# Another order of calls on four engines in the first six steps of an image pipeline

**Trace summary.** The page is one execution under the profiler, slowest core; times in us unless marked ns, Lnnn a source line. Parts: engine busy times, 40 slices in busy tenths (PEclk is TensorE's granted clock), DMA queues, the critical chain, the costliest instruction groups (busy, mean ns, idle before and its releaser), DMA issues. The chain is left out here.

```text
span 1884.1 us, 64783 instructions
## 1 busy us (share of the span) xinstructions
PE 1650.8 (88%) x19502; PEld 1277.5 (68%) x19503; DVE 1456.5 (77%) x4070; ACT 1281.1 (68%) x2417; POOL 1352.6 (72%) x2419
## 2 busy tenths in 40 slices
PE   6489999999999999999999999998622799999998
PEld 5357666676766767666676766765412689999997
DVE  5578888888888888888888888887358566666664
ACT  2367777777777777777777777775324567777774
POOL 5547777777777777777877777774258677777775
PEclk9689999999999999999999999998655899999999
DMA  6222222223222222222223222220074221111110
GB/s 142 55 47 54 72 59 60 69 52 76 53 63 66 57 72 52 71 58 61 68 52 76 52 67 62 58 54 21 14 177 128 53 59 54 55 54 51 53 56 21
DMA packets 132746, 118.78 MB, mean 63 GB/s; under 512 B 11600, under 2 KB 126143, under 8 KB 132683
## 3 DMA queue, kind: packets, MB, share of 16 engines
q1 hardware_dynamic: 121067, 98.38, 21.8%
q0 software_dynamic: 11616, 19.61, 3.0%
HBM read 86.81 MB, written 35.59 MB: 65 GB/s over the span
## 5 line engine op out<-in xcount | busy, mean ns | idle before, releaser
L1038 DVE TENSOR_REDUCE mx<-ps 128x4 f32<-128x788 f32 x384 | 374.9, 976 | 32.1 <-PE ps L820 19.1
L554 ACT ACTIVATE pt<-ps 128x788 f32<-128x788 f32 x384 | 317.9, 828 | 86.7 <-PE ps L740 86.5
L712 PE MATMUL ps<-wfs,xs 121*128 121x193 f16 x3072 | 307.5, 251 | 2.0 <-issue 1.9
L712 PEld LDWEIGHTS ps<-wfs,xs 121*128 121x128 f16 x3072 | 253.5, 99 | 33.9 <-issue 32.7
L1580 DVE TENSOR_TENSOR hl<-hf,hh 128x512 f16<-128x512 f32 x171 | 119.1, 696 | 147.6 <-ACT hh L1375 147.6
L1455 PE MATMUL ps<-xt,w1s 128*128 128x256 f16 x1710 | 198.7, 275 | 2.2 <-issue 2.2
L1346 POOL DMA_INDIRECT out_dram<-orow,xr x114 | 150.3, 1318 | 65.2 <-issue 51.6
L686 PE MATMUL ps<-wst,t 128*128 128x384 f16 (+1 forms) x1280 | 193.8, 290 | 3.4 <-DVE rb L1045 3.4
L755 PE MATMUL ps<-pt,va 128*32 128x197 f32 (+1 forms) x3072 | 170.2, 339 | 19.2 <-ACT pt L554 18.8
L740 PE MATMUL ps<-q2t,kms 64*128 64x197 f16 x1536 | 133.4, 250 | 56.5 <-ACT pt L554 53.9
L1455 PEld LDWEIGHTS ps<-xt,w1s 128*128 x1710 | 164.8, 98 | 24.1 <-issue 3.6
(11 more groups left out here) (249 smaller groups left out, 4158.6 us busy)
## 6 DMA issues: line engine op xcount, KB each, us to landing
xb<-in_xt_dram SPq DMA_DIRECT2D x64, 741.1 KB
xr<-records SPq DMA_DIRECT2D x57, 196.0 KB, 2.5
hp<-hx SPq DMA_DIRECT2D x64, 96.0 KB
hr<-hp SPq DMA_DIRECT2D x64, 96.0 KB
f<-in_L_ffn_w_dram SPq DMA_DIRECT2D x8, 576.0 KB
hp<-hx SPq DMA_DIRECT2D x64, 51.0 KB
hr<-hp SPq DMA_DIRECT2D x64, 51.0 KB
f<-in_L_ffn_w_dram SPq DMA_DIRECT2D x8, 384.0 KB
```

Source lines behind the costliest of these rows:

```text
L554: act.activation(pt[:, :, 2 * u:2 * u + 2, :].rearrange("p k c n -> p c k n"), ps[:, 2:4, 0:2 * TOK].rearrange("p c (k n) -> p c k n", k=2 ...
L712: last = pe.matmul(ps[:, 6, t * 256:t * 256 + D + 1], xs[:, a, k, t * P:(t + 1) * P], wfs[:, w, k, :], start=(k == 0 and j == 0), stop=(k ...
L1038: dve.tensor_reduce(mx[:, :, 2 * u:2 * u + 2].rearrange("p q i -> p i q"), ps[:, 0:2, 0:2 * TOK].rearrange("p i (q n) -> p i q n", q=2), A ...
```

**Old kernel.**

- time, median of 3 runs: 1884.48 us (1883.96 to 1885.46)
- profiled execution: 1885.9 us, its span 1884.1 us
- TensorE matmul, VectorE, ScalarE, GpSimd busy: 88%, 77%, 68%, 72%
- mean granted TensorE clock: 0.943 of full
- TensorE busy in 40 to 60, 60 to 80, 80 to 100 us: 7.61, 12.47, 13.03 of 20 us, clock 0.72, 0.68, 0.66
- TensorE busy in 100 to 120, 120 to 140 us: 15.60, 19.13 of 20 us, clock 0.92, 0.91
- TensorE busy in 160 to 180, 180 to 200 us: 18.75, 18.70 of 20 us, clock 1.00, 1.00
- `moments` (line 999) begins, steps -1 to 5: 42.05, 65.42, 82.43, 105.82, 128.63, 147.96, 167.53 us

**Task.**

```python
h = _L0_tok_ref(x, gamma, beta, W, b)                 # patches of x and its 4 shifts, norm, @ W
h = concatenate([cls_tok, h], axis=1)                 # 64 x 197 x 192
h = h + _L0_attn_ref(_layernorm(h), W_qkv, b_qkv, W_out, b_out)   # rotary q and k, softmax, @ v
h = h + _L0_ffn_ref(_layernorm(h), switch_w, switch_b, w1, b1, w2, b2)
...
def _L0_ffn_ref(x, switch_w, switch_b, w1, b1, w2, b2):
    probs = softmax(xf @ switch_w + switch_b)
    prob_max, routes = max(probs), argmax(probs)
    ...                                               # rank in the expert by probability
    keep = rank < capacity
    h = gelu(buf @ w1 + b1)
    y = where(keep, (h @ w2 + b2)[routes, rank], xf)
    return y * prob_max
```

**Modification.** A function `filling(s)` is true for the written-out steps -1 to 4. In these steps VectorE, ScalarE, GpSimd and TensorE make the same calls in another order; from step 5 on the order is the old one (the `else` branches, cut here, hold the lists that the minus lines show). No call is added or left out, and no call's body changes.

```diff
--- before.py
+++ after.py
@@ -254,6 +254,10 @@
             n = [s - k for k in range(5)]
             return n, [not isinstance(x, int) or 0 <= x < IMAGES for x in n]
 
+        def filling(s):
+
+            return isinstance(s, int) and s <= 4
+
         def embeds(s):
 
             return not isinstance(s, int) or s + 1 < IMAGES
@@ -457,20 +461,36 @@
                             pool.indirect_dma_start(records, bass.IndirectOffsetOnAxis(ap=idx[:, p, t:t + 1], axis=0), rec[:, p, t, :],
                                                     None, bounds_check=EXPERTS * REGION - 1, oob_is_err=False).then_inc(S[f"sc_done{p}"], 16)
 
-                rstd_1()
-                rstd_2()
-                logits()
-                pixels_low()
-                pixels()
-                numbers()
-                no_maxima()
-                counted()
-                rotated_low(0)
-                noted()
-                maxima_low()
-                rstd_0()
-                rotated_low(1)
-                scattered()
+                if filling(s):
+                    pixels_low()
+                    rstd_1()
+                    no_maxima()
+                    rstd_2()
+                    logits()
+                    counted()
+                    rotated_low(0)
+                    pixels()
+                    rotated_low(1)
+                    numbers()
+                    noted()
+                    maxima_low()
+                    rstd_0()
+                    scattered()
+                else:
...
             run_images(pool, step)
 
         @block.scalar
@@ -602,29 +622,54 @@
                         act.wait_ge(S["q_ps"], 2 * (m + 1))
                         act.activation(qks[:, p, :, 0:HEADS, 3, 0], mx[:, :, :], ACT.Copy).then_inc(S["m_hi"], 1)
 
-                square()
-                pixels_high()
-                queries2(0)
-                values()
-                exps(0)
-                queries2(1)
-                exps(1)
-                exps(2)
-                scaled_high()
-                exps(3)
-                context(0)
-                exps(4)
-                context(1)
-                exps(5)
-                arrived()
-                context(2)
-                rotated(0)
-                again(0)
-                chances()
-                rotated(1)
-                again(1)
-                context_turned()
-                maxima_high()
+                if filling(s):
+                    pixels_high()
+                    queries2(0)
+                    values()
+                    exps(0)
+                    exps(1)
+                    queries2(1)
+                    exps(2)
+                    scaled_high()
+                    context(0)
+                    exps(3)
+                    rotated(0)
+                    exps(4)
+                    chances()
+                    context(1)
+                    exps(5)
+                    arrived()
+                    square()
+                    context(2)
+                    again(0)
+                    rotated(1)
+                    again(1)
+                    maxima_high()
+                    context_turned()
+                else:
...
             run_images(act, step, weights_high)
 
         @block.tensor
@@ -858,41 +903,78 @@
                             last = pe.matmul(o, oneh[:, :], cum[:, p, t, :], start=False, stop=True)
                         last.then_inc(S["prefix"], 1)
 
-                queries2(0)
-                values()
-                keys(0)
-                scores_t(0)
-                queries2(1)
-                keys(1)
-                project(0)
-                scores_t(1)
-                queries(0)
-                scores_t(2)
-                weighted(0)
-                maxima(0)
-                scores_t(3)
-                queries(1)
-                project(1)
-                maxima(1)
-                scores_t(4)
-                weighted(1)
-                scores_t(5)
-                maxima(2)
-                arrive()
-                weighted(2)
-                maxima(3)
-                embed(0)
-                context(0)
-                maxima(4)
-                embed(1)
-                context(1)
-                maxima(5)
-                embed(2)
-                context_turned()
-                embed(3)
-                squares()
-                prefix()
-                context_out()
+                if filling(s):
+                    queries2(0)
+                    values()
+                    scores_t(0)
+                    keys(0)
+                    project(0)
+                    keys(1)
+                    scores_t(1)
+                    queries2(1)
+                    queries(0)
+                    scores_t(2)
+                    weighted(0)
+                    maxima(0)
+                    scores_t(3)
+                    queries(1)
+                    project(1)
+                    scores_t(4)
+                    weighted(1)
+                    scores_t(5)
+                    maxima(1)
+                    arrive()
+                    weighted(2)
+                    maxima(2)
+                    embed(0)
+                    maxima(3)
+                    context(0)
+                    embed(1)
+                    maxima(4)
+                    context(1)
+                    embed(2)
+                    maxima(5)
+                    prefix()
+                    context_turned()
+                    embed(3)
+                    squares()
+                    context_out()
+                else:
...
             run_images(pe, step, weights)
 
         @block.vector
@@ -1159,47 +1241,90 @@
                     if on_d:
                         norm2.mean()
 
-                added()
-                keys(0)
-                sums2()
-                sums1()
-                keys(1)
-                mean1()
-                rotate(0)
-                mean2()
-                queries(0)
-                pixels_low()
-                largest(0)
-                rotated(0)
-                scaled_low()
-                largest(1)
-                queries(1)
-                route(0)
-                largest(2)
-                rotate(1)
-                largest(3)
-                sums(0)
-                route(1)
-                divided(0)
-                largest(4)
-                rotated(1)
-                route(2)
-                sums(1)
-                route(3)
-                divided(1)
-                route(4)
-                route(5)
-                largest(5)
-                route(6)
-                route(7)
-                moments()
-                mean_squared()
-                route(8)
-                variance0()
-                route(9)
-                route(10)
-                route(11)
-                embedded()
+                if filling(s):
+                    added()
+                    sums1()
+                    sums2()
+                    mean1()
+                    keys(0)
+                    mean2()
+                    keys(1)
+                    rotate(0)
+                    queries(0)
+                    route(0)
+                    route(1)
+                    rotated(0)
+                    route(2)
+                    scaled_low()
+                    largest(0)
+                    route(3)
+                    queries(1)
+                    route(4)
+                    largest(1)
+                    route(5)
+                    pixels_low()
+                    largest(2)
+                    route(6)
+                    rotate(1)
+                    largest(3)
+                    sums(0)
+                    divided(0)
+                    rotated(1)
+                    largest(4)
+                    sums(1)
+                    divided(1)
+                    route(7)
+                    largest(5)
+                    moments()
+                    route(8)
+                    mean_squared()
+                    route(9)
+                    route(10)
+                    route(11)
+                    variance0()
+                    embedded()
+                else:
...
             run_images(dve, step, weights)
 
 
```

**Estimate beforehand.** While the pipeline fills, one image's chain through all engines was taken to bound steps 0 to 3. Saving 12 us there less 1.5 in step 4, about 10.5 us, gave 1874 us, 8 times in 10 within 1868.5 to 1880.

**Outcome.** Run time went down by 0.62%.

The change made the kernel faster by 0.6%: 1873.95 us (median of 6 runs, 1871.65 to 1877.8) against 1885.2 us (median of 6 runs, 1883.96 to 1887.22), a ratio of 0.9938 with a 95% interval of 0.9928 to 0.9947, or 11.25 us.

The account below looks back on a forecast made before the run.

Parts of the forecast that it names:

- 9.2 us from quick scaled rows in steps 0 to 3: Steps 0 to 3: with GpSimd quiet while VectorE scales, scaled rows fall from 12.3 us to 4 x 0.77, saving 9.2 us.
- About 3 us more from the calls moved behind the scaled rows on VectorE: VectorE's own `pixels_low` and one or two maxima move behind `scaled_low`; at 1.2 us each in three steps, about 3 us.
- the 12 us counted for these steps: Steps 0 to 3: total expected saving from quick scaled rows (9.2 us) and VectorE's moved calls (about 3 us).
- Step 4 gives back 1 to 2 us because routing stands ahead of the first maximum: Step 4: VectorE's first routing call, now before `scaled_low` and the first maximum, waits for GpSimd's logits, costing 1 to 2 us.
- The late squares fit beside the embedding: Filling steps: late squares' 1.5 and 3.6 us fit beside 5.6 us of embedding; if they miss its end, 1889 us.
- What is won is carried to the end: From step 5: old order and 19.6 us remain, TensorE is 94% busy, so the gain at the start lasts.

**Why the prediction was right, and where its steps were not.**

The forecast was 1874 us; 1873.95 us was measured.

The main cause is the one named: while the pipeline fills, VectorE's scaling of the normalized rows, on the path of the image, ran beside GpSimd's passes over the pixels, and the rows were held up: two rows that take 0.76 us together took 3.60 us in step 0, each about as long as the pass beside it. With a single wait added to the old kernel, so that GpSimd holds its passes back until the rows are scaled, and no order changed, the time fell from 1885.99 to 1873.28 us, as much as the whole change gives.

That the forecast was hit to 0.05 us is luck. The runs of the change lie as far as 6 us apart, one term of the sum was too small and another too large by about 2 us each, and the cause given for the loss in step 4 was not the right one.

- *9.2 us from quick scaled rows in steps 0 to 3.* Right as to the rows: they went from 12.3 to 3.0 us, 9.3 less. What keeping GpSimd away is worth was more: the single wait shortened these steps by 11.15 us, and GpSimd's and ScalarE's new orders without the other two shortened them by 11.45. Other VectorE calls with two operands in on-chip memory had been slowed too. In step 2, with that wait, VectorE's own pixel split went from 1.87 to 0.96 us, the sum of the rotary halves from 1.30 to 0.55 and the rows from 1.84 to 0.74, 2.76 us in all, and the step shortened by 2.79 us. In the other steps the lengths do not follow the rows so closely.
- *About 3 us more from the calls moved behind the scaled rows on VectorE.* Not borne out; about 1 us is what comparable traces show. In the profiled run steps 0 to 3 are 14.39 us shorter with the whole change, 3.2 us more than with the wait alone, but 2.8 us of that lie in step 2, whose granted clock was 0.90 in one run and 0.67 in the other. Two more runs with the change's order in these steps had 0.72 and 0.73 there and were 12.5 and 12.2 us shorter than before, so 1.0 to 1.3 us are left. The new order of VectorE and TensorE without that of GpSimd and ScalarE gave 1882.06 us against 1885.99, with the scaled rows still at 11.0 us and 0.4 us won over steps 0 to 5. So the 12 us counted for these steps came out (12.2 to 12.5 us, 14.4 in the run at the higher clock) because the first term was too small and this one too large.
- *Step 4 gives back 1 to 2 us because routing stands ahead of the first maximum.* The size was nearly right, 2.07 us; the mechanism failed. The wait for the logits was there (1.00 us), but with the routing calls moved behind the first maximum, that maximum began 0.8 us earlier and the step still took 21.39 us (21.40 with the change). In the traces TensorE's turn starts only 0.16 us later into the step than before, and the last quarter of the embedding 2.07 us later: it now stands behind the last group of scores, which waits 0.68 us for a maximum of VectorE, and VectorE had just spent 1.40 us, not 0.54, on a sum of rotary halves beside GpSimd's sums of squares. The forecast looked at VectorE's list alone and read neither where the change had moved the calls on TensorE nor what GpSimd's later passes would meet. How the 2.07 us divide stays open, since no run undid either.
- *The late squares fit beside the embedding.* Right: in steps 0 to 3 GpSimd finished the sums 0.7 to 2.4 us before TensorE reached `squares` behind the embedding (in step 0 at 61.82 and 62.66 us). That the passes would be out of everybody's way there is not so: VectorE's second sum of rotary halves ran beside them and took 1.11, 1.05 and 1.40 us in steps 2, 3 and 4, where 0.55 us is its length when undisturbed.
- *What is won is carried to the end.* Right: 11.42 us at `moments` of step 5, 12.3 us in the span of the profiled run; the loop takes 19.5 us a step in both.

The Trainium skill, "SBUF — State Buffer", section "Who interferes with whom", says that a VectorE instruction with two inputs in that memory and a GpSimd instruction that reads it share one read interface, and that the one that issues second is blocked until the other ends. The trace agrees: two rows of 414 ns took 1696 and 1986 ns beside passes of 1.67 and 1.95 us. It also says what is spared, a VectorE instruction with at most one such input, unless it runs in a mode that uses both of that engine's ports. The trace agrees here too: the maxima, which read one operand from the accumulator banks, took 967 to 981 ns between 40 and 125 us before, among them one of 0.97 us at 90.92 us inside a GpSimd pass of 2.57 us.

**What to carry to other kernels.**

When the same instruction takes four times as long in one stretch as in another, look at what another engine does at that moment before rearranging its own queue; here one wait on the engine with time to spare was worth as much as new orders on four engines. If a list of calls is reordered, follow each wait to its producer's list as well, since a consumer moved forward gains nothing behind a producer moved back. And once such a collision is found, check every call that the moved pass can meet, and the neighbouring steps too: with step 4 in the old order the collision came back there and the two rows took 1.4 us longer, and in the new order the moved passes met another VectorE call, which took up to 0.85 us longer.

**What the runs showed that was not expected.**

- The granted TensorE clock in the filling steps is not fixed by the order of calls. Three runs with the same calls in steps 0 to 3 had 0.90, 0.72 and 0.73 in step 2, whose length was 17.78, 18.59 and 18.62 us. In the first the eight transposes of the turn took 0.51 us in all, as at the full 2.4 GHz of later steps, and 0.84 us in the others. A difference of a microsecond in such a step needs more than one trace.
- The collision is narrow. In step 4 of the kernel before GpSimd's pass began at 138.03 us, when the two scaled rows (from 137.52 us) were all but done, and they took 0.77 us; with the steps ahead of it reordered the pass came 0.12 us behind the first row's start, and the pair took 2.16 us.
